# A four-layer convolution-and-attention kernel: block-0 maxima contracted over all 128 rows, and TensorE products of a constant at the opening and in the middle

## The chip, the cores and the metric

The kernel runs on the 8 cores of one Trainium2 chip. Each core computes one image of a batch of 8 and the cores exchange nothing. The metric is the device time of the slowest core in microseconds (us). Cores 0 to 3 lie on one die, cores 4 to 7 on the other.

## The reference

An image has 64 channels and 64 x 64 = 4096 pixels. Four layers run one after another on it, cut here to what matters:

```python
# layer 0: 1x1 convolutions on fake-quantised x, attention over pixels
xq = fq_act(x, s_in); q, k, v = conv1x1(xq, fq_weight(w)) + b        # 32 channels each
z  = softmax(q^T k) v;  x = fq_act(xq + conv1x1(fq_act(z, s_in), fq_weight(wp)) + bp, s_out)
# layer 1: softmax over exp(-|q_n - k_m|^2 / (2 sigma^2)), values v, 64 channels
x = x + reshape(softmax(exp(-dist2 / (2 sigma^2))) v)
# layer 2: two 3x3 convolutions of signs with scaled sign weights, PReLU between
out1 = prelu(x + 0.25 * signconv(sign(x + b11), w3) + b12, a1) + b13
x    = prelu(out1 + 0.25 * signconv(sign(out1 + b21), w_pw) + b22, a2) + b23
# layer 3: attention with 8-channel queries and keys, softmax over the other axis
beta = softmax(f^T g, axis=1);  x = gamma * (h beta) + x
```

Layers 0 and 3 need the greatest score of each query before its exponentials, since the softmax has to be shifted by it. This search for maxima is what the change works on.

## The kernel before

Queries go in 4 blocks of 1024 pixels, keys in 32 chunks of 128. An attention layer is 128 steps, one (block, chunk) each. In a step TensorE (PE) makes the scores (L1055), ScalarE (ACT) the exponentials (L893), PE the weighted values (L1084 in layer 0, L1108 in the others), and GpSimd (POOL), VectorE (DVE), DMA and PE share the sums of the exponentials. The work is laid out by hand over numbered slots: `lay(slot, kind, ...)` puts a task in a slot, and each engine walks the slots in order and issues its part of each task, PE in the slot itself, ACT and POOL one slot later, DVE two slots later. So the order on each engine is fixed by that table, and semaphores hold it together.

The maxima of blocks 1 to 3 of a layer are found while the block before is in its steps (L1197). Those of block 0 have nothing to run beside, neither in layer 0, at the opening of the program, nor in layer 3, behind the convolutions ("the middle"). For them the kernel uses `wide_maximum`: 32 pairs of PSUM banks per layer. For each pair PE makes one product into the first bank (the score against a nearer half of keys) and, into the second bank, the difference of two scores; ACT takes the positive part of the difference (L844), and DVE adds it to the first bank and reduces to a maximum (L1261). In layer 0 that is three products of 96 rows by 512 columns (L1177, L1178, L1179), where the stationary side is `q` or its negative `negated` and the moving side is `k`; in layer 3 it is two products of 64 rows (L1173 with `evens`, L1174 with `negated`), against `tile1`, which occupies half of `k`. `negated` lies in the buffer `zt`, `evens` in `unnorm`, and the trace shows them by these names. Three pairs of banks take turns, so pair i waits until DVE has read pair i-3.

Around them: `project` (L927) makes queries and keys of a block of pixels, `transposed_values` (L956) its values, `project_tiles` (L938 into a bank of its own, then L944 into `ps_m`) the layer-3 queries and keys, which ACT and DVE finish (L774, L776, L1392, L1395). After the 32 pairs of block 0, DVE takes the greatest (L1380), POOL splits it (L653, L655), and PE turns it into rows (L964) before the first scores. `warm(count)` makes `count` products of a zero buffer named `nothing`, 128 rows by 512 columns, whose result nobody reads: 12 at the opening, and 4 in each of two slots of the middle.

## Time and profile before

| | us |
|---|---|
| median of 3 runs | 843.7 (842.66 to 844.66) |
| the profiled execution, its own time | 840.8 |
| its span, slowest core (core 1) | 838.2 |
| spans of the other cores | 833.8 to 837.8 |
| PE busy on core 1 | 765.9 (91% of the span) |
| ACT, POOL, DVE busy | 603.3, 613.3, 502.4 |

The profile page is of core 1, one execution. A busy time says how long an engine had an instruction in work. Matmuls are pipelined, so two of them overlap in the trace, and the distance between two starts, not the duration of one, is what one costs in a row. PEclk is the clock that was granted to TensorE as a share of full speed: 1.0 is 2.4 GHz, 0.5 is 1.2 GHz, and a figure between them is a mean over a stretch with both. Times in the windows and timelines count from the start of the span of that core.

### The profile page before, as it was taken

The page shows a single profiled execution, that of the slowest core. Times are in us where ns is not written, and L with a number is a line of the kernel's source. Part 1 is how long each engine was busy: PE and PEld are TensorE (multiplying, and loading weights), DVE is VectorE, ACT ScalarE, POOL GpSimd, SP SyncE. Part 2 cuts the span into 40 slices and gives each one's busy share as a digit, 9 for nine tenths or more (in the row PEclk, how much of TensorE's full clock was granted, in tenths as well). Part 3 has the DMA queues.
Part 4 walks back from the last instruction along what each step waited for, and adds up shares of the span by engine and source line. Part 5 has one row for each costly group of instructions (what it writes and reads, how often), then busy time and mean ns, then how long its engine had stood idle before and what let it go on. Part 6 is the DMA issues. An engine that isn't in the chain of part 4 may idle for free.

```text
span 838.2 us, 13040 instructions; the slowest of 8 cores (833.8 to 838.2 us)
## 1 busy us (share of the span) xinstructions
PE 765.9 (91%) x4864; PEld 221.0 (26%) x4864; DVE 502.4 (60%) x735; ACT 603.3 (72%) x857; POOL 613.3 (73%) x415
## 2 busy tenths in 40 slices
PE   4789999999999899999999999767989989989997
PEld 1232333333333322222221221331222222222222
DVE  6777878768826664069230120357668888778372
ACT  1565666675687789999999999276646756657683
POOL 8606789779769876699799799460039888789595
PEclk9798999999999999999999999999569999999999
DMA  5102853935820000000000000000006818449142
GB/s 137 37 21 67 161 101 101 179 70 135 166 45 7 14 1 21 1 1 0 1 1 1 1 0 1 1 1 1 0 1 143 159 59 164 92 114 172 45 89 48
DMA packets 17630, 49.44 MB, mean 59 GB/s; under 512 B 3104, under 2 KB 5792, under 8 KB 17568
## 3 DMA queue, kind: packets, MB, share of 16 engines
q0 software_dynamic: 11520, 41.95, 24.3%
q1 hardware_dynamic: 6048, 6.67, 2.9%
q8 instruction: 38, 0.62, 0.3%
q14 instruction: 24, 0.20, 0.1%
HBM read 2.86 MB, written 1.05 MB: 5 GB/s over the span
## 4 chain that ended last, share of the span: by engine, by line
PE 65%; ACT 10%; issue 10%; DVE 8%; POOL 6%; DMA 1%; ACTq 0%; SPq 0%; DVEq 0%; POOLq 0%
PE ps_o L1108 21%; PE ps_s L1055 11%; PE ps_o L1084 8%; PE ps_m L1197 6%; POOL sum_p L694 4%; PE ps_s L1197 4%; ACT probs L868 3%; PE ps_d L1121 3%; ACT sim L888 2%; ACT probs L893 1%; PE ps_s L1173 1%; PE ps_s L1174 1%; DVE sim L1261 1%; PE ps_d L1150 1%; PE ps_d L956 1%
## 5 line engine op out<-in xcount | busy, mean ns | idle before, releaser
L694 POOL TENSOR_TENSOR sum_p<-sum_p,probs 128x1024 f32<-128x1024 f32 x171 | 429.0, 2509 | 36.9 <-ACT probs L893 17.6
L893 ACT ACTIVATE probs<-ps_s 128x512 f32<-128x512 f32 x512 | 277.0, 596 | 136.2 <-PE ps_s L1055 130.1
L1108 PE MATMUL ps_o<-probs,values 128*64 128x512 f32 x1024 | 280.0, 626 | 13.2 <-ACT probs L868 9.0
L1266 DVE TENSOR_REDUCE maxes<-ps_m 128x1 f32<-128x512 f32 x252 | 167.7, 685 | 32.4 <-PE ps_m L1197 28.9
L1055 PE MATMUL ps_s<-q,k 128*128 128x512 f16 x512 | 156.7, 387 | 4.2 <-ACT probs L893 2.9
L888 ACT ACTIVATE sim<-ps_s 128x1024 f32<-128x1024 f32 x128 | 130.2, 1093 | 6.9 <-PE ps_s L1055 6.7
L868 ACT ACTIVATE probs<-sim 128x2048 f32<-128x2048 f32 x64 | 126.9, 1982 | 1.6 <-PE ps_o L1108 1.5
L1266 DVE TENSOR_REDUCE maxes<-ps_s 128x1 f32<-128x512 f32 x132 | 90.7, 687 | 25.3 <-PE ps_s L1197 16.1
L1197 PE MATMUL ps_m<-k,q 96*128 96x512 f16 (+1 forms) x252 | 88.2, 399 | 3.3 <-DVE maxes L1266 2.8
L1084 PE MATMUL ps_o<-probs,values 128*32 128x256 f32 x1024 | 82.0, 392 | 0.3 <-ACT unnorm L755 0.3
L603 DVE COPY unnorm<-ps_o 128x512 f32<-128x512 f32 x4 | 2.8, 692 | 127.5 <-PE ps_d L1121 83.5
L1108 PEld LDWEIGHTS ps_o<-probs,values 128*64 128x64 f32 x1024 | 51.6, 136 | 100.8 <-issue 57.3
L714 POOL DMA_DIRECT2D sum_v<-probs x67 | 65.2, 982 | 17.6 <-ACT probs L893 13.0
L1055 PEld LDWEIGHTS ps_s<-q,k 128*128 128x128 f16 x512 | 37.2, 98 | 120.1 <-issue 44.6
L694 POOL TENSOR_TENSOR sum_p<-probs 128x1024 f32<-128x1024 f32 x12 | 29.3, 2443 | 51.6 <-ACT probs L893 35.6
L1515 DVE TENSOR_TENSOR sum_v<-sum_v,probs 128x1024 f32<-128x1024 f32 x26 | 51.0, 1960 | 24.4 <-ACT probs L893 15.9
L671 POOL TENSOR_SCALAR own<-own 128x8 f32<-128x8 f32 x8 | 3.9, 481 | 82.0 <-DVE own L1380 82.0
L1055 PE MATMUL ps_s<-k,q 32*128 32x512 f16 x256 | 51.9, 395 | 1.2 <-ACT probs L893 1.2
L1197 PE MATMUL ps_s<-k,q 96*128 96x512 f16 (+1 forms) x132 | 52.2, 395 | 0.6 <-DVE maxes L1266 0.4
L1197 PEld LDWEIGHTS ps_m<-k,q 96*128 96x128 f16 (+1 forms) x252 | 21.1, 95 | 75.5 <-DVE maxes L1266 65.2
L1261 DVE CUSTOM_DVE_ANT_0 sim<-ps_s,sim 128x512 f32<-128x512 f32 x44 | 30.1, 691 | 12.8 <-ACT sim L844 10.1
L844 ACT ACTIVATE sim<-ps_s 128x512 f32<-128x512 f32 x44 | 26.2, 597 | 13.8 <-PE ps_s L1179 7.6
(211 smaller groups left out, 735.1 us busy)
## 6 DMA issues: line engine op xcount, KB each, us to landing
sum_v<-probs POOLq DMA_DIRECT2D x80, 512.0 KB, 4.7
xin<-in_x SPq DMA_DIRECT2D x4, 256.0 KB, 7.4
out<-x SPq DMA_DIRECT2D x4, 256.0 KB, 3.5
q<-high SPq DMA_DIRECT2D x28, 32.0 KB, 1.9
k<-high SPq DMA_DIRECT2D x28, 32.0 KB, 1.9
x<-in_convn SPq DMA_DIRECT2D x1, 576.0 KB, 9.6
q<-low SPq DMA_DIRECT2D x14, 32.0 KB, 1.9
k<-low SPq DMA_DIRECT2D x14, 32.0 KB, 1.9
```

The lines of the kernel that those rows point to most:

```text
L694: tt(total[:, :], other, probs_of(L, g), ALU.add).then_inc(pool_sum[L], 1)
L714: pool.dma_start(total, probs_of(L, g), accum_op=ALU.add).then_inc(queue_sum[L][chain], 16)
L868: act.activation(probs[:, to:to + 2, :], sim[:, at:at + 2, :], ACT.Exp).then_inc(probs_ready[1], 1)
L888: act.activation(sim[:, g % 4, :], s_tile(g), ACT.Exp).then_inc(sim_ready, 1)
L893: act.activation(probs_of(L, g)[:, bank(t)], landing(score_bank(L, g, t)), ACT.Exp)\
L1055: mm = pe.matmul(ps_s[:, at, :], keys, queries, start=True, stop=True)
L1084: mm = pe.matmul(ps_o[D * a:D * (a + 1), col:col + width], left, right[:, a * width:(a + 1) * width], start=(c == 0 and n == 0), stop=(las ...
L1108: mm = pe.matmul(ps_o[half(t), :], values[L][:, c, :], probs_of(L, g)[:, bank(t)], start=(c == 0), stop=(c == CHUNKS - 1))
L1197: pe.matmul(landing(at), left, right, start=True, stop=True).then_inc(max_ready[L], 1)
L1261: dve.tensor_tensor_reduce(excess(i), landing(pair_banks(i)[0]), excess(i), 1.0, LEAST, ALU.add, ALU.max, maxes[:, at:at + 1]).then_inc(ma ...
L1266: dve.tensor_reduce(maxes[:, at:at + 1], landing(max_bank(L, i)), AX.X, ALU.max).then_inc(max_taken[L], 1)
L1515: tt(total, other, probs_of(L, g), ALU.add).then_inc(vector_sum[L], 1)
```

## The change

All three products of layer 0's block-0 maxima and both of layer 3's now take all 128 rows of their operands. The rows that were left out are made zero on the stationary side: DVE clears 32 rows of `q` and of `negated` at its start, POOL clears 64 more rows of `evens` in the middle, and DVE clears 64 rows of `negated` while it finishes the first layer-3 tiles. The constant buffer is renamed `filler` and holds ones. `warm` gets a bank as a second argument and is laid in more places: 12 products before and 12 behind the third `project` at the opening, 8 before layer 0's maxima are turned to rows, 8 between the two convolutions, 8 behind them, and 8 inside `project_tiles` for the second to fourth tile.

```diff
@@ lay_out_start
     for j, (slot, bank, at) in enumerate(((2, SPARE, 3), (2, SUMS, 5), (3, SPARE, 6), (4, SUMS, 7))):
+        if j == 2:
+            lay(slot, "warm", 12, 3)
         lay(slot, "qk", 0, j, bank)
         lay(at, "v", 0, j, None, MAX_BANK + j % 2)
+    lay(3, "warm", 12, 3)
     lay_out_wide_maxima(0, (4, 5, 6, 7))
@@ lay_out_middle
+    lay(m + 7, "warm", 8)
+    lay(m + 11, "warm", 8)
     for slot, j, bank in ((12, 0, SPARE), (13, 1, SUMS), (14, 2, SPARE), (15, 3, SUMS)):
         lay(m + slot, "tiles", j, bank)
@@ POOL
-            starts = [(nothing[:, :], 0.0), (ones[:, :], 1.0)]
+            starts = [(filler[:, :], 1.0), (ones[:, :], 1.0)]
@@ POOL, slot MIDDLE_WORK + 1
-                    pool.memset(evens[PARTS:P, :], 0.0).then_inc(negated_ready[3], 1)
+                    pool.memset(evens[PARTS:P, :], 0.0).then_inc(rows_cleared[3], 1)
+                    pool.wait_ge(rows_cleared[3], 1)
+                    pool.memset(evens[0:2 * D, :], 0.0).then_inc(rows_cleared[3], 1)
+                    pool.wait_ge(rows_cleared[3], 2)
@@ PE
-            def warm(count):
-
-                into(MAX_BANK + 1)
+            def warm(count, at=MAX_BANK + 1):
+
+                into(at)
                 for _ in range(count):
-                    pe.matmul(landing(MAX_BANK + 1), nothing[:, 0:P], nothing[:, :], start=True, stop=True)
+                    pe.matmul(landing(at), filler[:, 0:P], filler[:, :], start=True, stop=True)
@@ project_tiles, between its two groups of products
+                if j:
+                    warm(8, j)
@@ wide_maximum
-                    pe.wait_ge(negated_ready[L], 4 if L == 3 else 1)
+                    pe.wait_ge(negated_ready[L], {0: 1, 3: 4}[L])
+                    pe.wait_ge(rows_cleared[L], 2)
                 if L == 3:
-                    pe.matmul(landing(first), evens[half(1), queries], tile1[half(1), bank(keys)], start=True, stop=True)
-                    mm = pe.matmul(landing(second), negated[half(1), queries], tile1[half(1), bank(keys)], start=True, stop=True)
+                    pe.matmul(landing(first), evens[:, queries], tile1[:, bank(keys)], start=True, stop=True)
+                    mm = pe.matmul(landing(second), negated[:, queries], tile1[:, bank(keys)], start=True, stop=True)
                 else:
-                    own, nearer, farther = q[L][0:PARTS, queries], k[L][0:PARTS, pixels(keys, 0)], k[L][0:PARTS, pixels(keys, 1)]
+                    own, nearer, farther = q[L][:, queries], k[L][:, pixels(keys, 0)], k[L][:, pixels(keys, 1)]
                     pe.matmul(landing(second), own, farther, start=True, stop=False)
                     pe.matmul(landing(first), own, nearer, start=True, stop=True)
-                    mm = pe.matmul(landing(second), negated[0:PARTS, queries], nearer, start=False, stop=True)
+                    mm = pe.matmul(landing(second), negated[:, queries], nearer, start=False, stop=True)
@@ PE, where the maxima become rows
+                    if L == 0 and j == 0:
+                        warm(8, SUMS)
                     pe.wait_ge(own_ready[L], j + 1)
@@ DVE, first instructions
             def prepare():
+                dve.memset(q[0][PARTS:P, 0:BLOCK], 0.0).then_inc(rows_cleared[0], 1)
+                dve.memset(negated[PARTS:P, :], 0.0).then_inc(rows_cleared[0], 1)
@@ finish_tiles, j == 0
                     dve.wait_ge(tile_ready, 2)
+                    dve.memset(negated[0:2 * D, :], 0.0).then_inc(negated_ready[3], 1)
```

The order on TensorE at the opening, before. `ps_d<-xq,wall` is a `project`, `ps_m<-wall,xq` a `transposed_values`, the rows with `k` are the products of the maxima:

```order
L920 MATMUL ps_m<-nothing 128x512 x12
L927 MATMUL ps_d<-xq,wall 64x512 x2
L927 MATMUL ps_o<-xq,wall 64x512 x2
L956 MATMUL ps_m<-wall,xq 128x64 x4
L927 MATMUL ps_d<-xq,wall 64x512 x2
L1177 MATMUL ps_s<-k,q 128x512
```

And in the changed kernel, whose line numbers are 9 to 12 higher:

```order
L929 MATMUL ps_m<-filler 128x512 x12
L936 MATMUL ps_d<-xq,wall 64x512 x2
L936 MATMUL ps_o<-xq,wall 64x512 x2
L967 MATMUL ps_m<-wall,xq 128x64 x4
L929 MATMUL ps_s<-filler 128x512 x12
L936 MATMUL ps_d<-xq,wall 64x512 x2
L929 MATMUL ps_s<-filler 128x512 x12
L1189 MATMUL ps_s<-k,q 128x512
```

Nothing is reordered there; 24 products stand in front of the first maximum, 12 of them also in front of the third `project`.

The order on TensorE in the middle, before, from the convolutions (`padded,conv_w`) over the tiles (`x,wall`) to the first layer-3 maximum (`k,unnorm`):

```order
L989 MATMUL ps_s<-padded,conv_w 64x512 x96
L938 MATMUL ps_d<-x,wall 32x512 x4
L944 MATMUL ps_m<-x,wall 128x512 x2
L938 MATMUL ps_o<-x,wall 32x512 x4
L944 MATMUL ps_m<-x,wall 128x512 x2
L938 MATMUL ps_d<-x,wall 32x512 x4
```

And in the changed kernel (the tiles go on in the same way up to the fourth):

```order
L1000 MATMUL ps_s<-padded,conv_w 64x512 x48
L929 MATMUL ps_m<-filler 128x512 x8
L1000 MATMUL ps_s<-padded,conv_w 64x512 x48
L929 MATMUL ps_m<-filler 128x512 x8
L947 MATMUL ps_d<-x,wall 32x512 x4
L955 MATMUL ps_m<-x,wall 128x512 x2
L947 MATMUL ps_o<-x,wall 32x512 x4
L929 MATMUL ps_s<-filler 128x512 x8
L955 MATMUL ps_m<-x,wall 128x512 x2
L947 MATMUL ps_d<-x,wall 32x512 x4
```

The 96 products of the convolutions are parted in two halves by 8 products, 8 more stand in front of the first tile, and 8 between the two groups of each later tile.

## Rows read from the trace of the kernel before

**Rows 1.** The page of core 1: TensorE's clock in 40 slices of the span.
```profile
PEclk9798999999999999999999999999569999999999
```
**Rows 2.** Windows of core 1; columns: stretch, length, busy by engine, clock, DMA.
```profile
30.00:35.00 5.00, 4.99 (x15) 1.65 (x14) 2.79 (x8) 2.53 (x6) 4.46 (x11) 0.61 0.21 54
...
28.00:33.00 5.00, 4.94 (x12) 1.71 (x13) 2.14 (x6) 1.79 (x3) 4.18 (x14) 0.50 0.17 46
35.00:50.00 15.00, 13.76 (x62) 5.07 (x63) 12.54 (x35) 11.13 (x19) 1.48 (x1) 1.00 0.16 40
587.00:612.00 25.00, 24.89 (x60) 5.99 (x58) 17.78 (x53) 15.93 (x27) 0.00 (x0) 0.50 0.00 0
582.00:586.00 4.00, 3.26 (x15) 0.98 (x13) 3.18 (x7) 3.46 (x7) 0.00 (x0) 1.00 0.00 0
```
**Rows 3.** Timeline, core 1, PE, layer-3 maxima: start, us, instruction, idle before.
```profile
582.45 0.39 PE L1173 MATMUL ps_s<-k,unnorm 64*128 64x512 f16 x1
...
583.96 0.39 PE L1173 MATMUL ps_m<-k,unnorm 64*128 64x512 f16 x1 [0.48 <-DVE q L1395]
...
586.18 0.37 PE L1173 MATMUL ps_m<-k,unnorm 64*128 64x512 f16 x1 [0.31 <-DVE maxes L1261]
...
611.10 0.58 PE L1173 MATMUL ps_s<-k,unnorm 64*128 64x512 f16 x1
```
**Rows 4.** Timeline of core 7, PE: the first and the twelfth pair of the same maxima.
```profile
582.04 0.39 PE L1173 MATMUL ps_s<-k,unnorm 64*128 64x512 f16 x1
...
590.85 0.37 PE L1173 MATMUL ps_m<-k,unnorm 64*128 64x512 f16 x1 [0.76 <-ACT sim L844]
```
**Rows 5.** Timeline of core 1, PE, the opening.
```profile
9.77 4.52 PE L920 MATMUL ps_m<-nothing 128*128 128x512 f16 x12
...
20.07 1.15 PE L956 MATMUL ps_m<-wall,xq 128*128 128x64 f32 x8
...
28.06 0.59 PE L1177 MATMUL ps_s<-k,q 96*128 96x512 f16 x1 [4.16 <-DVE zt L1350]
```
**Rows 6.** Timeline of core 2, PE, the opening: the same places.
```profile
20.22 1.97 PE L956 MATMUL ps_m<-wall,xq 128*128 128x64 f32 x8
...
25.89 0.61 PE L1177 MATMUL ps_s<-k,q 96*128 96x512 f16 x1
```
**Rows 7.** Timeline of core 1, PE: layer-0 maxima, two pairs that lie three apart.
```profile
40.03 0.38 PE L1177 MATMUL ps_m<-k,q 96*128 96x512 f16 x1 [0.33 <-DVE maxes L1261]
...
42.46 0.38 PE L1177 MATMUL ps_m<-k,q 96*128 96x512 f16 x1 [0.33 <-DVE maxes L1261]
```
**Rows 8.** Windows of core 1, the end of layer 0's maxima and the first steps.
```profile
50.00:58.00 8.00, 6.47 (x27) 2.77 (x25) 3.83 (x13) 3.44 (x7) 0.00 (x0) 0.79 0.02 5
...
63.00:72.00 9.00, 7.49 (x32) 2.39 (x33) 5.16 (x8) 4.43 (x8) 2.99 (x4) 0.62 0.01 2
```
**Rows 9.** Windows of core 2 and core 0: the opening, then the first steps.
```profile
25.00:30.00 5.00, 5.00 (x15) 1.51 (x12) 2.04 (x5) 1.97 (x4) 4.54 (x7) 0.53 0.20 50
...
63.00:72.00 9.00, 7.79 (x44) 2.70 (x45) 6.28 (x10) 5.51 (x10) 3.05 (x3) 0.81 0.01 2
```
**Rows 10.** Timeline of core 1, PE: maxima turned to rows, in layer 0 and in layer 3.
```profile
64.02 0.41 PE L964 MATMUL ps_d<-ident,own_parts 128*32 128x128 f16 x8 [1.97 <-POOL own_parts L655]
...
614.83 0.62 PE L964 MATMUL ps_m<-ident,own_parts 128*32 128x128 f16 x8 [2.72 <-POOL own_parts L655]
```
**Rows 11.** Timeline of core 1, PE: second convolution, then the third and fourth tile.
```profile
558.99 4.48 PE L989 MATMUL ps_s<-padded,conv_w 128*64 128x512 bf16 x24 [4.24 <-ACT padded L755]
...
576.64 1.13 PE L944 MATMUL ps_m<-x,wall 64*128 64x512 f32 x4 [0.66 <-DVE q L1395]
...
580.30 1.13 PE L944 MATMUL ps_m<-x,wall 64*128 64x512 f32 x4 [1.54 <-DVE q L1395]
```
**Rows 12.** Timeline of core 1: POOL's clearing of `evens`, and its next work.
```profile
539.19 0.95 POOL L733 MEMSET unnorm<- 32x1024 f16 x1 [9.04 <-DVE tab L1494]
...
542.04 8.26 POOL L543 TENSOR_SCALAR padded<-x,vec 64x512 bf16<-64x512 f32 x4 [1.91 <-DVE x L1460]
```

More of the change, by code:

```diff
@@ L357, in program @@
         ident = sb("ident", [P, P], F16)
-        nothing = sb("nothing", [P, HALF], F16)
+        filler = sb("filler", [P, HALF], F16)
         high = sb("high", [P, 2, HALF], F16)
@@ L507, in program @@
         negated_ready = sems("negated_ready", (0, 3))
+        rows_cleared = sems("rows_cleared", (0, 3))
         excess_ready = sems("excess_ready", (0, 3))
```

## The prediction

> **What bounds the kernel now.** I read the page first [rows 1]: TensorE's clock is weak in two places, in the first four slices (0.7 in the second) and in the two slices from 587 to 629 us, at 0.5 and 0.6. PE is the busiest engine nearly everywhere, so a slow clock there is time on the path. Then the windows of those places [rows 2]. From 587 to 612 us, 25 us long, PE has an instruction in work for 24.89 us and still has 0.50 of its clock. These are layer 3's block-0 maxima, products of 64 rows. A few us earlier, 582 to 586, the same products ran at 1.00. At the opening, 28 to 33, products of 96 rows start at 0.50 with PE as busy (4.94 of 5.00), but there the clock comes back: 35 to 50 is at 1.00 throughout, with PE no busier than in the 25 us. So being busy does not raise the clock by itself; what sets the two places apart is the number of rows, 96 against 64. That is the reading on which everything rests.
>
> The timeline of the maxima gives the prices. At full clock three pairs of layer 3 take 586.18 - 583.96 = 2.22 us, 0.74 a pair [rows 3]; there PE waits for DVE's read of three pairs before, so the ring PE, ACT, DVE sets the pace. At half clock the whole of it, first to last pair, took 611.10 - 582.45 = 28.65 us [rows 3]. In layer 0 three pairs at full clock take 42.46 - 40.03 = 2.43, 0.81 a pair [rows 7]; at half clock 12 products fill 5 us [rows 2], 0.42 each, three to a pair, 1.28. A 512-column product is thus 0.42 us at 1.2 GHz and half, 0.21, at 2.4.
>
> **The change part by part.** I work on core 1, the slowest, and then ask which core is the slowest afterwards.
>
> (a) Layer 3's maxima at 128 rows. Rows do not lengthen a product. Layer 0's pair is three products of 96 rows in 0.81 us, and the clock stayed at 2.4 GHz beside it for 15 us [rows 2]. Layer 3's pair is two products of 64 rows in 0.74 us, less than half of that work, and the clock fell to 1.2 and stayed there. Two products of 128 rows in 0.74 us are within a few per cent of layer 0's pair. I take it that the clock stays up. Zeros count too: the 12 opening products have only zeros and took 4.52 us [rows 5], less than 12 x 0.42 = 5.1 and more than 2.6, so the clock rose during them. New length: 31 x 0.74 = 22.9, plus the delay by the values' product that lies between: core 7, whose clock held there, took 590.85 - 582.04 = 8.81 for 11 intervals instead of 8.14 [rows 4], so 0.7. Sum 23.6, against 28.65: -5.05, and -0.35 for the last pair's own product on the way to DVE. **-5.4**. Bounds: 0 (clock falls as before) to -6.
>
> (b) Behind it PE sits 2.72 us until the rows [rows 10], and the first steps are thin (32 rows). I expect the clock to fall there and to come back as late as now; only the time until it falls is gained, **-0.7** (0 to -3).
>
> (c) Opening. On core 1 the first maximum waits for `negated` at 28.06, 4.16 us after PE's last work [rows 5]. Values end at 21.2; then 12 products (2.6), the project (1.1, as the x4 of rows 11), 12 more (2.6): 27.5, still in front of 28.06. So the products are hidden, PE has no gap, and the maxima start at full clock. Now the clock is low until 33.9 (0.61 over 30 to 35 is 3.9 us low and 1.1 high) [rows 2], 5.8 us or 4.5 pairs of 1.28; at 0.81 they save **-2.1**. Core 2 is another matter: its values' product took 1.97 instead of 1.15 [rows 6], so its clock was down before the constant's products begin at 22.2. They start at 0.42 each, and I take the clock back after some 4 us of them, sooner than after core 1's 5.8 us of 96-row products: 12 end at 26.8, project 27.9, 12 more 30.5. Its first maximum moves from 25.89 to 30.5, +4.6, less what low clock costs now, 3 pairs x 0.47 up to 29.7 (0.53 over 25 to 30) [rows 9]: **+3.2**. Bounds for a core: -2.5 to +5.
>
> (d) The later low stretch of layer 0's maxima: 50 to 58 at 0.79 [rows 8] is 2 x 0.21 x 8 = 3.4 us low, costing (1 - 0.81/1.28) of it, 1.25. Wider products carry a third more rows across the gap of PE there. **-1.25** on core 1; -2.5 on core 2 and its like, with 6.8 us low.
>
> (e) 8 products before the rows: 1.7 us in an idle 1.97 [rows 10], hidden at full clock; at half clock 3.4, so +1.4. They keep the clock up into the first steps: 63 to 72 is at 0.62, or 6.8 us low, on core 1, at 0.81 and 44 instead of 32 products on core 0 [rows 8, 9]. Halving would give at most 3.4; DVE's reductions of the maxima bind as well. **-1.6** (0 to -3.4).
>
> (f) 8 between the convolutions, in an idle 4.24 [rows 11]: hidden. The gap left is 2.5, and in about half of the cores the clock should survive: **-0.4**.
>
> (g) 8 in front of the first tile: PE had no gap there, so they delay it by 1.7; I take half of it, 0.9, since ACT is still at the second convolution's joins then. Inside the tiles a period is 580.30 - 576.64 = 3.66 now, in which PE waits 1.54 for DVE [rows 11]; 8 products need 1.7, so PE binds by 0.2 in each of two periods. The period before is at low clock now (PE waits only 0.66), which gives back some 0.25. **+1.05** on core 1; bounds -1 to +5.7, three times 3.4 - 1.54, if the products run at 0.42.
>
> (h) Clearing. On POOL one more clearing of 1024 columns, 0.95, in an idle 1.91 in front of its next work [rows 12]: hidden; without that cover +0.95. On DVE no clearing of this kind is in the trace; by POOL's row each is 0 to 0.95. The two at the start lie before DVE has any input; the one in the tiles delays only work that waits for ACT anyway. 0, at most +0.5. For a price of its own: the Trainium skill, VectorE: DVE Perf Modes (Zero memsets can be issued as uint32), says that a memset takes one cycle an element and can be issued over 4-byte elements; by it 1024 fp16 columns would be about 0.5 us, an estimate, and the sum would be the same. No run here shows it yet.
>
> **Sum.** Core 1: -5.4 - 0.7 - 2.1 - 1.25 - 1.6 - 0.4 + 1.05 = -10.4, span 827.8. Core 2, from 837.3: +3.2 - 2.5 - 1.6 for layer 0 (-0.9), +0.1 in the middle, -5.4 - 0.7: -6.9, 830.4. Core 1's and core 2's openings differ by chance, and a cold one like core 2's among eight is likelier than not, so I take 830.4: -7.8 from 838.2. In the profiled execution's own time 840.8 - 7.8 = 833.0, which is 0.9907 of it; the median of the runs, 843.7, lies 2.9 above that execution, and 0.9907 of it is **835.9**. The gain is not lost later: behind these stages each core runs through layers at PE's pace.
>
> **The rivals.**
> 1. The 128-row maxima of layer 3 hold the clock only in part. For: they are a little less work in a time than layer 0's pair, and no row shows this case. Against: at half clock they fill PE whole, with all rows, more than the 96-row products that brought the clock back at the opening. Half of (a) and (b) goes: 835.9 + 3.1 = 839.
> 2. Rows are not what decides. For: nothing in the trace but the lack of a third case. Then (a), (b) and (d) are nothing and the added products alone act: 835.9 + 5.4 + 0.7 + 0.4 = 842.4.
> The Trainium skill, TensorE: Matmul & The Clock Gate (HAM oscillation), ties the clock to how busy PE has been and wants idle gaps closed; by that rule the 25 us without a gap should already be at 2.4 GHz and widening buys nothing. The trace disagrees: 24.89 of 25.00 us busy at 0.50 [rows 2].
> 3. Slower: the constant's products stand in front of real work in PE's queue and run at 1.2 GHz. The place is the tiles: 8 x 0.42 = 3.4 against a gap of 1.54, +1.9 on three tiles, +3.4 for the 8 ahead of them, +1.4 at layer 0's rows, +3 at the opening: +13 at worst, against a gain that is then only (a) and half of the rest, -7: 850; half of the delays, 847, is what I take. It decides if the clock is low when they start and does not rise within the 8. Against: they are the densest work PE has, and the tiles before them ran at 1.00 on most of the span.
> 4. The change does what it says, but the cores wait elsewhere: DVE or ACT set the pace of the maxima and of the first steps already. Against: at half clock pairs wait for PE. About 843.5.
> 5. No core has a cold opening: core 1's -10.4 and its like, its 0.9876 of 843.7: 833.3.
>
> **How the numbers follow.** Forecast 835.9 with its own range 833 to 839: 0.60. Rival 1 0.12, rival 2 0.05, rival 3 0.06, rival 4 0.05, rival 5 0.12. A measurement of this kernel can tell 0.2%, 1.7 us, from no change. Faster than 842.0 are the forecast, rivals 5 and 1 and the near side of 2 (0.02): 0.86; within 0.2% the rest of 2 and rival 4: 0.08; slower 0.06. Leaving out rivals 2, 3 and 4 and a little at the low end, the range is 831.5 to 841.5.
>
> **What would show it.** PEclk at 1.00 through layer 3's maxima, first to last pair in 23 to 25 us (a); the clock low again within a few us of the rows in layer 3 (b); the first maximum of layer 0 at full clock, at 26 to 28 us on most cores and near 30 on one or two (c); no low stretch from 62 to 72 us (e); a tile period of 3.8 to 3.9 us in which PE does not wait (g). Wrong would be: half clock in the maxima with 128 rows, constant's products 0.42 us apart in the tiles, or a first maximum late on all cores.

## The result, and the profile after

The changed kernel takes 835.1 us (median of three runs, 833.21 to 836.46) beside 843.3 for the kernel before on the same chip: a ratio of 0.9899, 95% interval 0.987 to 0.9928. Timed again later, it gave 0.9907 (0.9881 to 0.9934). The forecast time was 835.9 us, the forecast ratio 0.9907. Some executions, whatever the kernel, are disturbed and last tens of us longer (one of the changed kernel's four took 908 us, and with it the median would be 835.8); they are left out here and in the table below.

The profiled execution took 836.5 us. First the spans, four of the eight cores (core, span, mean clock):

```profile
core 1: 832.2 us, clock 0.982
core 2: 823.1 us, clock 0.992
...
core 5: 833.1 us, clock 0.982
...
core 7: 834.3 us, clock 0.977
```

The mean clock, 0.95 to 0.96 before, is 0.98 to 0.99. The slowest core is now core 7, and the spans lie 11 us apart instead of 4. Its page, whose PEclk line answers to [rows 1]:

```profile
PE 766.9 (92%) x4936; PEld 224.2 (27%) x4936; DVE 501.7 (60%) x738; ACT 603.4 (72%) x857; POOL 614.1 (74%) x416
...
PEclk8899999999999999999999999999969999999999
```

Of the two weak slices at 587 to 629 us one is left (0.6), and later: it is no longer in layer 3's maxima, but behind them. The windows of core 7 answer to [rows 2] (stretch, length, busy time of PE, PEld, DVE, ACT, POOL, clock, DMA share, GB/s):

```profile
16.00:26.00 10.00, 9.49 (x26) 3.98 (x27) 8.18 (x12) 4.17 (x7) 9.29 (x11) 0.50 0.05 13
...
582.00:603.00 21.00, 16.86 (x65) 4.55 (x64) 17.71 (x57) 16.68 (x30) 0.00 (x0) 1.00 0.00 1
603.00:606.00 3.00, 0.28 (x2) 0.03 (x1) 1.94 (x7) 0.82 (x2) 0.64 (x3) 1.00 0.00 0
606.00:620.00 14.00, 13.34 (x50) 4.06 (x50) 8.23 (x13) 5.82 (x11) 7.19 (x4) 0.51 0.00 1
```

The 128-row maxima run at 1.00 from one end to the other, with PE in work for 16.86 of 21.00 us, while the 64-row ones sat at 0.50 with 24.89 of 25.00. Behind them PE does almost nothing for 3 us, and then the clock is low for 14. The opening of the same core is the cold one that the forecast described (PE timeline: start, us, instruction, idle before), beside [rows 5, 6]:

```profile
20.12 1.97 PE L967 MATMUL ps_m<-wall,xq 128*128 128x64 f32 x8
21.88 4.80 PE L929 MATMUL ps_s<-filler 128*128 128x512 f16 x12
26.61 1.07 PE L936 MATMUL ps_d<-xq,wall 64*64 64x512 f32 x4
27.61 2.76 PE L929 MATMUL ps_s<-filler 128*128 128x512 f16 x12
30.21 0.38 PE L1189 MATMUL ps_s<-k,q 128*128 128x512 f16 x1
```

The values' product takes 1.97 us, the first twelve products of the constant 4.80, the second twelve 2.76, and the first maximum stands at 30.21; 30.5 was forecast. The tiles (PE timeline of core 7, beside [rows 11]):

```profile
567.59 1.90 PE L929 MATMUL ps_s<-filler 128*128 128x512 f16 x8
569.42 1.13 PE L955 MATMUL ps_m<-x,wall 64*128 64x512 f32 x4
570.48 1.06 PE L947 MATMUL ps_d<-x,wall 64*32 64x512 f32 x8
571.48 1.90 PE L929 MATMUL ps_s<-filler 128*128 128x512 f16 x8
573.31 1.13 PE L955 MATMUL ps_m<-x,wall 64*128 64x512 f32 x4
```

A period is 573.31 - 569.42 = 3.89 us, and no row has an idle time: PE is the bound there. The clearing on DVE is one row of its timeline:

```profile
569.31 0.48 DVE L1414 MEMSET zt<- 64x512 uint32 x1 [0.16 <-DVE q L1411]
```

It takes 0.48 us. The Trainium skill, VectorE: DVE Perf Modes (Zero memsets can be issued as uint32), from which the forecast estimated about 0.5 us for 1024 fp16 columns, agrees with this row.

**The new loss.** From the 17th score of layer 3 to the end of the core, the kernel before takes 192.7 us (mean over the cores) and the changed one 195.3, though the change edits nothing there. From the 17th score to the first of the next query block it is 25.3 us on every core before, and 25.7 to 28.2 now. On core 1 the place looks like this (timelines of POOL, DVE, PE and ACT put together):

```profile
636.38 1.64 POOL L720 DMA_DIRECT2D sum_v<-probs  x1
639.08 0.85 POOL L720 DMA_DIRECT2D sum_v<-probs  x1 [1.06 <-ACT probs L902]
643.84 0.87 POOL L720 DMA_DIRECT2D sum_v<-probs  x1 [1.52 <-DMA sum_v<-probs]
...
653.85 0.22 DVE L1396 TENSOR_REDUCE own<-maxes 128x8 f32<-128x64 f32 x1
655.97 0.96 POOL L677 TENSOR_SCALAR own<-own 128x8 f32<-128x8 f32 x1
...
657.67 0.41 PE L975 MATMUL ps_m<-ident,own_parts 128*32 128x128 f16 x8 [1.73 <-POOL own_parts L661]
660.98 1.09 ACT L902 ACTIVATE probs<-ps_s 128x512 f32<-128x512 f32 x2 [3.99 <-PE ps_s L1066]
```

POOL issues a transfer that adds probabilities to `sum_v` every 3 us. The one of 643.84 has to wait 1.52 us for an earlier one, and POOL's queue is late from there on. It begins its work on the next block's own maxima 655.97 - 653.85 = 2.12 us behind DVE's reduction, where 0.7 us is usual (0.73 on the same core of e8 below), the rows follow, and ACT, which has just run short of scores, waits 3.99 us. The DMA view of the same core from 636.3 to 643.8 shows what ran beside the transfer of 636.38:

```profile
q0 software_dynamic: 361, 1.34, 95.3%
q8 instruction: 1, 0.02, 1.4%
q14 instruction: 1, 0.01, 0.3%
...
sum_v<-probs POOLq DMA_DIRECT2D x2, 512.0 KB, 7.0
```

The loss is largest, 2.3 to 2.9 us, on cores 1, 3, 5 and 7, whose first steps are the latest and whose spans are the longest, so that it weighs more in the time of the slowest core than in the mean.

### The profile page after: what moved, and what is told of

Same layout as the page of the kernel before. It is cut to its first block, busy times and chain, and to the rows that moved or that the text cites. A ratio compares the mean times of both kernels' runs of the same rounds, so it can differ in the third digit from the quotient of the medians.

```text
span 834.3 us, 13188 instructions; the slowest of 8 cores (823.1 to 834.3 us)
## 1 busy us (share of the span) xinstructions
PE 766.9 (92%) x4936; PEld 224.2 (27%) x4936; DVE 501.7 (60%) x738; ACT 603.4 (72%) x857; POOL 614.1 (74%) x416
## 3 DMA queue, kind: packets, MB, share of 16 engines
HBM read 2.86 MB, written 1.05 MB: 5 GB/s over the span
## 4 chain that ended last, share of the span: by engine, by line
PE 62%; issue 11%; ACT 10%; POOL 8%; DVE 7%; DMA 1%; ACTq 0%; DVEq 0%; POOLq 0%; SPq 0%
PE ps_o L1119 20%; PE ps_s L1066 10%; PE ps_o L1095 8%; PE ps_m L1209 6%; POOL sum_p L700 5%; ACT probs L877 4%; PE ps_s L1209 3%; PE ps_d L1132 3%; ACT sim L897 2%; PE ps_s L929 2%; DVE sim L1275 1%; ACT sim L853 1%; ACT probs L902 1%; DVE maxes L1280 1%; PE ps_d L967 1%
## 5 line engine op out<-in xcount | busy, mean ns | idle before, releaser
L1119 PE MATMUL ps_o<-probs,values 128*64 128x512 f32 x1024 | 282.0, 630 | 13.9 <-ACT probs L877 9.6
L720 POOL DMA_DIRECT2D sum_v<-probs x67 | 67.3, 1013 | 18.2 <-ACT probs L902 12.5
L700 POOL TENSOR_TENSOR sum_p<-probs 128x1024 f32<-128x1024 f32 x12 | 29.3, 2444 | 50.6 <-ACT probs L902 35.4
L1532 DVE TENSOR_TENSOR sum_v<-sum_v,probs 128x1024 f32<-128x1024 f32 x26 | 50.9, 1957 | 24.6 <-ACT probs L902 15.9
L1095 PEld LDWEIGHTS ps_o<-probs,values 128*32 128x32 f32 x1024 | 20.3, 108 | 52.6 <-issue 38.8
```

The lines of the kernel that those rows point to most:

```text
L700: tt(total[:, :], other, probs_of(L, g), ALU.add).then_inc(pool_sum[L], 1)
L720: pool.dma_start(total, probs_of(L, g), accum_op=ALU.add).then_inc(queue_sum[L][chain], 16)
L1095: mm = pe.matmul(ps_o[D * a:D * (a + 1), col:col + width], left, right[:, a * width:(a + 1) * width], start=(c == 0 and n == 0), stop=(las ...
L1119: mm = pe.matmul(ps_o[half(t), :], values[L][:, c, :], probs_of(L, g)[:, bank(t)], start=(c == 0), stop=(c == CHUNKS - 1))
L1532: tt(total, other, probs_of(L, g), ALU.add).then_inc(vector_sum[L], 1)
```

## The experiments

All edits are to the changed kernel unless said otherwise, and all ratios are to the kernel before, on the same chip. The runs were made on several chips, so kernels are compared by their ratios. The distances are read from the traces of all eight cores; the column "L3 maxima" counts to the end of the last product, "conv. to first L3 maximum" from the end of the second convolution. In the expectations of e1 to e4 "scores 16 to 32" was counted to the first score of the next block (25.3 us before), in those of the other runs to the last of the same block (23.4 us before).

| run | median, us | ratio (95%) | L3 maxima, us | conv. to first L3 maximum | rows to 9th score | 17th score to next block | 17th score to end, mean |
|---|---|---|---|---|---|---|---|
| before (profiled) | 843.3 | 1 | 27.1 to 29.8 | 15.1 to 18.8 | 17.7 to 19.9 | 25.3 | 192.7 |
| changed | 835.1 | 0.9899 (.9870-.9928) | 24.0 | 16.5 | 17.9 to 19.8 | 25.7 to 28.2 | 195.3 |
| e1 products only | 841.1 | 0.9977 (.9961-.9992) | 27.2 to 29.8 | 16.6 | 18.8 to 19.8 | 25.8 to 29.3 | 195.6 |
| e2 width only | 835.7 | 0.9911 (.9890-.9932) | 24.0 | 15.6 to 18.7 | 18.3 to 19.8 | 25.3 | 191.3 |
| e3 no tile products | 830.6 | 0.9854 (.9828-.9879) | 24.0 | 15.3 to 18.7 | 18.3 to 19.8 | 25.3 | 193.3 |
| e4 filled layer 3 | 831.7 | 0.9870 (.9847-.9894) | 24.0 | 16.5 | 16.7 | 25.8 to 28.2 | 195.3 |
| e7 small tile products | 831.8 | 0.9861 (.9838-.9884) | 24.0 | 15.3 to 15.7 | 18.3 to 18.7 | 26.0 to 27.6 | 195.3 |
| e8 changed, shifted | 831.1 | 0.9856 (.9835-.9878) | 24.0 | 16.5 | 17.9 to 19.8 | 25.3 | 192.5 |
| e5b fuller opening | 829.2 | 0.9828 (.9806-.9850) | 24.0 | 15.9 to 18.7 | 17.1 to 19.8 | 25.3 to 25.6 | 192.6 |
| e9 all | 829.0 | 0.9830 (.9808-.9851) | 24.0 | 15.5 to 16.3 | 16.7 | 25.8 to 27.5 | 193.4 |
| e14 changed again | 834.9 | 0.9907 (.9881-.9934) | 24.0 | 16.5 | 17.9 to 19.8 | 25.9 to 28.1 | 195.8 |
| e12 before, shifted | 844.1 | 1.0021 (1.0006-1.0037) | 27.1 to 29.8 | 15.6 to 18.8 | 17.7 to 19.9 | 26.1 to 29.4 | 194.7 |
| e13 constant 0.0 | 834.7 | 0.9906 (.9871-.9940) | 24.0 | 16.5 | 17.9 to 19.8 | 25.9 to 28.3 | 195.7 |
| e11 all, fewer small | 830.1 | 0.9849 (.9822-.9876) | 24.0 | 15.6 to 18.7 | 16.7 | 25.9 to 27.6 | 193.6 |

**e1, the products without the width.**

```diff
-                    pe.matmul(landing(first), evens[:, queries], tile1[:, bank(keys)], start=True, stop=True)
+                    pe.matmul(landing(first), evens[half(1), queries], tile1[half(1), bank(keys)], start=True, stop=True)
...
-                    own, nearer, farther = q[L][:, queries], k[L][:, pixels(keys, 0)], k[L][:, pixels(keys, 1)]
+                    own, nearer, farther = q[L][0:PARTS, queries], k[L][0:PARTS, pixels(keys, 0)], k[L][0:PARTS, pixels(keys, 1)]
```

> The changed kernel with the maxima contracted over 96 rows in the first layer and 64 in the last again; all added products and clearing stay. Theory A (the rows hold the clock): the maxima of the last layer run at a granted clock of 0.50 again and take 28 to 30 us instead of 24.0, the clock comes back as late behind them as in the kernel before, and those of the first layer lose some of their gain; 840 to 841.5 us. Theory B (the added products ahead of the phase hold the clock, the rows do nothing): the maxima stay at 24.0 us and 1.00, and the time is that of the changed kernel, 835 to 837 us.

841.1 us, ratio 0.9977: theory A. Two windows of its core 0, columns as above, the head of the maxima and the rest:

```profile
574.00:577.00 3.00, 2.39 (x9) 0.45 (x7) 2.80 (x6) 2.47 (x5) 0.00 (x0) 0.96 0.00 0
577.00:603.00 26.00, 25.55 (x63) 6.30 (x62) 18.87 (x55) 16.64 (x29) 0.00 (x0) 0.50 0.00 1
```

The added products bring the clock to the maxima at full speed, and 64 rows lose it there. With PE busy for 25.55 of 26.00 us it stays at 0.50. So the rows decide; where between 64 and 128 rows the limit lies in this place is not shown. The rule of the Trainium skill that stood against this (TensorE: Matmul & The Clock Gate, HAM oscillation: the clock follows how busy PE is, so close its idle gaps) would have these 26 us at full speed and the changed kernel's 21 us, busy for 16.86, no faster; the traces say the opposite at this place. For the 3 us of near idleness ahead of 606 on core 7 the rule and the trace agree. The later loss is in this kernel too, whose instructions are as many as the changed kernel's: the packet lies 32 to 34 us behind the first score, and 195.6 us pass from the 17th score to the end.

**e2, the width without the products.**

```diff
-            lay(slot, "warm", 12, 3)
...
-    lay(3, "warm", 12, 3)
...
-    lay(m + 7, "warm", 8)
-    lay(m + 11, "warm", 8)
...
-                    warm(8, j)
...
-                        warm(8, SUMS)
```

> The changed kernel without any of the added products: maxima over 128 rows and the clearing alone. Theory A (the rows bring the gain, the products give and take about as much): the maxima of the last layer take 24.0 us at 1.00 if the clock is up when they begin, the distance from the convolution to the first of them is 15.5 us again (1.0 less), the opening loses some 2 us and the first layer's first steps 1.6; 835 to 838 us. Theory B (the products are needed for the clock to be up when the maxima begin): the last layer's maxima start at 0.50 and take 26 us or more, 838 to 841 us.

835.7 us, 0.9911: theory A, and as much gain as the whole change. The maxima take 24.0 us on all cores though nothing is done ahead of them. The products' own effects are there too: without them layer 0's first to ninth score takes 13.9 to 14.3 us instead of 12.1, and layer 0's maxima 30.8 to 33.1 instead of 29.7 to 31.0. What hides this gain of the products in the total is the last column: 191.3 us here, with the packet at 22 to 24 us, against 195.3. My price of 1.0 us for the tiles held only on five cores; on three (4, 5 and 7) the clock fell inside the tiles, and the convolution stands 18.7 us ahead of the first maximum.

**e3, no products in the tiles.**

```diff
-    lay(m + 11, "warm", 8)
...
-                if j:
-                    warm(8, j)
```

> The changed kernel without the 8 products in each of three tiles and the 8 behind the convolutions' middle. Theory A (they cost 1 us of TensorE's own time and the 128 rows hold the clock without them): convolution to first maximum 15.5 us, maxima 24.0 us at 1.00, 834.5 to 835.5 us. Theory B (they keep the clock through the tiles): a stretch at 0.50 lies in the tiles or at the head of the maxima, 24.0 us become 25 to 27, and the time is 836 to 838 us.

830.6 us, 0.9854, where I had expected 834.5 to 835.5 at best: neither theory had this. On the way to the maxima six cores behave as theory A says (15.3 to 16.0 us) and two as theory B (18.7). Core 2 is one of these (its windows, the tiles and then the maxima):

```profile
565.00:579.00 14.00, 11.55 (x36) 3.58 (x37) 8.01 (x11) 5.37 (x7) 0.00 (x0) 0.52 0.00 0
579.00:603.00 24.00, 19.05 (x74) 5.29 (x73) 19.83 (x60) 18.72 (x33) 0.00 (x0) 1.00 0.00 1
```

So the tile products do what they are for, and on the average of the cores 16.5 us with them is 16.5 without. The gain lies elsewhere: the 17th score stands 25.3 us ahead of the next block on every core, as in the kernel before. Something that these 32 products cost appears 60 us behind them. The packets lie at 14 to 15 and 38 to 39 us here; the transfers issued at 35 to 37 us take 5.9 to 6.4, and still nothing is lost at the block's end.

**e4, the gaps of layer 3's first steps filled.**

```diff
-                    if L == 0 and j == 0:
-                        warm(8, SUMS)
+                    if j == 0:
+                        warm(8 if L == 0 else 12, SUMS)
...
+for _slot, _count in ((-2, 4), (-1, 2), (0, 4), (1, 4)):
+    lay(START[3] + _slot, "warm", _count, SUMS)
```

> The changed kernel with 12 more products of the constant ahead of the last layer's first rows and 4, 2, 4 and 4 in the slots around its first step, where TensorE waits now. Theory A (the clock that falls behind the last layer's maxima delays its first steps, on the cores where it comes back late also the sums of GpSimd at the end of its first block): no stretch at 0.50 of 10 to 14 us behind the maxima, first steps 1 to 2 us shorter on cores 1, 3, 5 and 7, and scores 16 to 32 in 25.6 to 26.2 us on every core instead of 27.6 to 28.2 on those four; 831 to 833 us. Theory B (the loss at the end of the block comes from a sum or a transfer that does not depend on the clock): the low stretch goes, the loss of 1.5 to 2.5 us stays, 835 to 836 us. Theory C: the products stand in the way of work that would have run, 837 us or more.

831.7 us, in the range of theory A, but for half of its reasons. Core 1 behind the maxima (window, then PE timeline):

```profile
602.00:620.00 18.00, 17.61 (x102) 6.45 (x100) 12.73 (x24) 8.20 (x16) 9.52 (x7) 1.00 0.00 1
```
```profile
602.64 2.75 PE L931 MATMUL ps_o<-filler 128*128 128x512 f16 x12 [0.28 <-ACT sim L855]
605.32 0.41 PE L977 MATMUL ps_m<-ident,own_parts 128*32 128x128 f16 x8
605.66 1.04 PE L931 MATMUL ps_o<-filler 128*128 128x512 f16 x4
```

The low stretch is gone, and from the rows to the ninth score it is 16.7 us on every core instead of 17.9 to 19.8: the loss behind the maxima is the clock's, 2.2 us on the mean. The loss at the block's end stays on all cores (25.8 to 28.2), as theory B had it; the packet, now at 27 us, meets a transfer issued at 24.7 us, which takes 5.9 to 6.8. These are two losses, and theory A had joined them.

**e7, tile products of 8 columns.** The instructions stay, their time goes.

```diff
+            def small(count, at=MAX_BANK + 1):
+                into(at)
+                for _ in range(count):
+                    pe.matmul(landing(at)[:, 0:8], filler[:, 0:P], filler[:, 0:8], start=True, stop=True)
...
-    lay(m + 11, "warm", 8)
+    lay(m + 11, "small", 8)
...
-                    warm(8, j)
+                    small(8, j)
```

> The changed kernel with the 24 products in the tiles and the 8 behind the convolutions' middle cut to 8 columns each: as many instructions of TensorE as in the changed kernel, but hardly any of their time. Theory F (the number of instructions matters: it moves the moment at which TensorE's next stretch of code is brought in, by the queue named instruction, onto GpSimd's summing transfers at the end of the last layer's first block): the 16 KB packet lies 31 to 35 us behind the last layer's first score as in the changed kernel, a summing transfer issued there takes 6.3 us or more instead of 5.4, scores 16 to 32 take 24 to 26 us, the convolution to the first maximum 15.5 to 16 us, and the time is 832.5 to 834.5 us. Theory T (their time matters: they shift TensorE against GpSimd): scores 16 to 32 take 23.4 us as without them, packet or no packet, and the time is 830 to 831.5 us.

831.8 us. The time is a little under the range of theory F, the mechanism is F's: the packet lies 32 to 33 us behind the first score, the transfer that it meets takes 6.6 to 7.2 us, and the stretch is 26.0 to 27.6 us. From the 17th score to the end it is 195.3 us, exactly the changed kernel's, with products that take next to no time. Theory T is out.

**e8, the changed kernel with 56 small products between the convolutions.**

```diff
     lay(m + 7, "warm", 8)
+    lay(m + 7, "small", 56)
```

> The changed kernel with all its products and 56 more of 8 columns between the two convolutions, where TensorE waits. Theory F: the 16 KB packet moves from 32 to 34 us behind the last layer's first score to 20 to 23 us, where it lay in the kernel before; no summing transfer of the first block's end takes over 6 us, scores 16 to 32 take 23.4 us on every core; 832.5 to 834 us. Theory T: the products in the tiles still stand, scores 16 to 32 take 24 to 26 us, 835.5 to 837 us.

831.1 us, 0.9856: more work than the changed kernel, and by the ratios some 4 us faster, which is also faster than the 832.5 to 834 us that theory F expected. The packet lies at 21.5 to 23.6 us. POOL's timeline on core 1 at the place where the changed kernel waited, and the DMA view from 638.2 to 643.9:

```profile
638.24 1.64 POOL L721 DMA_DIRECT2D sum_v<-probs  x1
640.95 0.85 POOL L721 DMA_DIRECT2D sum_v<-probs  x1 [1.06 <-ACT probs L903]
643.96 1.06 POOL L721 DMA_DIRECT2D sum_v<-probs  x1
```
```profile
q0 software_dynamic: 277, 1.00, 94.1%
q14 instruction: 1, 0.01, 0.4%
...
sum_v<-probs POOLq DMA_DIRECT2D x2, 512.0 KB, 5.4
```

Between the second and the third issue lie 643.96 - 640.95 = 3.01 us instead of 643.84 - 639.08 = 4.76, there is no wait for a transfer, and no packet of q8, only the small one of q14, which is in both. All cores take 25.3 us and the end comes 192.5 us behind the 17th score. The profiled execution had four cold openings (first maximum at 30.0 to 30.8), more than the changed kernel's; even so the mean span is 826.9 against 829.1.

**e5b, the tiles' products out and the opening filled.**

```diff
-            warm(12)
+            warm(18)
...
+        if j == 1:
+            lay(slot, "warm", 4, 3)
```

> The changed kernel without the tiles' products, with 18 instead of 12 products before the first projection and 4 more between the first and the second. Theory A (the slow stretch at 16 to 26 us on one or two cores of a run, which makes the slowest core, comes from TensorE's pauses there): the first maximum stands at 28.5 us or earlier on all cores (29.2 and 30.2 on the latest core of the two kernels seen), 829 to 830.5 us. Theory B (the opening is late by the loads of x on these cores, whatever TensorE does): first maxima still reach 29 us on some core, 830.6 us or more.

829.2 us, 0.9828. The first maximum stands at 26.4 to 27.7 us on all eight cores, as theory A says; in e9 and e11, with the same opening, at 26.0 to 27.8. In the eight profiled executions with the change's opening it was at 29.0 or later on ten of 64 cores. Core 4's opening:

```profile
10.23 6.84 PE L930 MATMUL ps_m<-filler 128*128 128x512 f16 x18
17.00 1.08 PE L937 MATMUL ps_d<-xq,wall 64*64 64x512 f32 x4
18.01 1.04 PE L930 MATMUL ps_s<-filler 128*128 128x512 f16 x4
...
19.98 1.10 PE L966 MATMUL ps_m<-wall,xq 128*128 128x64 f32 x8
```

PE has no pause, and the values' product takes 1.10 us instead of 1.97. The packet is at 34 to 36 us, and still only 25.3 to 25.6 are spent: the transfer that it meets (6.4 to 6.6 us on cores 1, 3 and 6) is one later in the chain, and POOL issues the eleventh transfer of the block 28.1 to 28.5 us behind the ninth score, against 28.5 to 29.4 in the changed kernel and 27.8 to 27.9 in e8. So the loss depends on which transfer the packet meets; e3 shows the same.

**e9, everything together.** e3, e4 and e5b, and 50 small products between the convolutions.

> The version that the findings so far point to: 128 rows, no products in the tiles, 12 products ahead of the last layer's first rows and 14 around its first step, the fuller opening, and 50 products of 8 columns between the convolutions that move the packet of code to 19 to 23 us behind the last layer's first score. If both the clock behind the maxima (2 to 3 us) and the packet's place count: rows to ninth score 16.7 us, scores 16 to 32 in 23.4 us, 826 to 828 us. If the filled steps only move the loss on: 829 to 831 us.

829.0 us, 0.9830, at the near edge of the second expectation. From the rows to the ninth score it is 16.7, the packets lie at 20 and 42 us, but the last stretch is 25.8 to 27.5. Transfers at 18.9 and 40.0 us now take 5.9 and 6.8 us (core 1). That POOL's chain of sums has less slack now that the first steps are 2 us faster would explain the rest; it is argued, not shown. The mean span is the lowest of all, 823.5, but core 6 with 827.6 sets the time. It is as fast as e5b, no faster; both beat the changed kernel.

**e14, the changed kernel again.**

> The changed kernel itself, timed again so that the other runs of this call have it on the same chip beside them. A ratio to the kernel before of 0.988 to 0.991; in its profile the 16 KB packet of TensorE's code 31 to 35 us behind the last layer's first score and scores 16 to 32 in 23.7 to 26 us on every core.

834.9 us, 0.9907, as expected in all points. The intervals of e3, e8, e5b, e9 and e11 end below the lower end of this one, 0.9881, though that of e3 only just; those of e4 and e7 reach just above it.

**e12, the kernel before with 65 small products between its convolutions.**

```diff
+    lay(m + 7, "small", 65)
     for slot, j, bank in ((12, 0, SPARE), (13, 1, SUMS), (14, 2, SPARE), (15, 3, SUMS)):
```

> The kernel before with 65 products of 8 columns between the two convolutions, where TensorE waits 4 us, and nothing else. Theory F (the place of the packet of code alone costs time): the packet moves from 21 to 30 to 35 us behind the last layer's first score, a summing transfer takes 6.3 us or more, scores 16 to 32 take 24 to 26 us instead of 23.4, and the kernel is 0.5 to 2.5 us slower than before. Theory N (the loss at the block's end needs something else of the change): scores 16 to 32 stay at 23.4 us and the time within 0.5 us.

844.1 us, 1.0021 (1.0006 to 1.0037): slower, by about 1.8 us, with nothing of the change in it. The packets are at 10 to 14 and 31.3 to 33.6 us, where they were at 21 to 23 and 46 to 48: with more instructions ahead of it, each comes earlier. POOL on core 1, the kernel before first, then e12, at the same three transfers:

```profile
645.76 1.64 POOL L714 DMA_DIRECT2D sum_v<-probs  x1
648.30 0.85 POOL L714 DMA_DIRECT2D sum_v<-probs  x1 [0.89 <-ACT probs L893]
...
651.48 0.89 POOL L714 DMA_DIRECT2D sum_v<-probs  x1
```
```profile
650.75 1.63 POOL L715 DMA_DIRECT2D sum_v<-probs  x1
653.27 0.85 POOL L715 DMA_DIRECT2D sum_v<-probs  x1 [0.89 <-ACT probs L894]
...
657.92 0.87 POOL L715 DMA_DIRECT2D sum_v<-probs  x1 [1.40 <-DMA sum_v<-probs]
```

3.18 us become 4.65, with the wait for the transfer (6.9 us to land) that the changed kernel has too. Theory F is shown from the other side: the place of the code's packet makes every core lose 0.7 to 4.1 us at the block's end, and the kernel about 0.2% in all. A part of the total may be chance: three cores here, and one before, lost the clock in the tiles (18.8 us). Over all the kernels that leave layer 3's first steps alone the picture is the same: with the packet at 21 to 24 us (before, e2, e8) every core takes 25.3 us, with the packet at 31 to 35 (changed, e1, e7, e12, e13, e14) it is 25.7 to 29.4; later, at 34 to 39 (e5b, e3), it is 25.3 to 25.6 again. The traces of all cores also give the price of a meeting: the sixth transfer of the block takes 4.6 to 5.5 us (mean 5.2) where no such packet falls in it and 5.4 to 7.4 (mean 6.6) where one does.

**e13, a constant of 0.0.**

```diff
-            starts = [(filler[:, :], 1.0), (ones[:, :], 1.0)]
+            starts = [(filler[:, :], 0.0), (ones[:, :], 1.0)]
```

> The changed kernel with a constant of 0.0 instead of 1.0 in all added and old products of the constant. Theory A (what is multiplied doesn't matter for the clock): the low stretches lie where they lie in the changed kernel, none in the last layer's maxima, and the time is that of the changed kernel within 1 us. Theory B (only products of ones count): the opening and the convolutions' middle show the low stretches of the kernel before, scores 1 to 9 of the first layer take 13 to 14.6 us instead of 12.1, and the time is 838 us or more.

834.7 us, 0.9906, beside e14's 0.9907. The first nine scores of layer 0 take 12.1 us, layer 3's maxima 24.0: theory A. What is multiplied makes no difference here.

**e11, e9 with 24 small products.**

> The fullest version (128 rows, no products in the tiles, filled rows and first steps of the last layer, filled opening) with 24 instead of 50 products of 8 columns between the convolutions: the packet of code moves from 19.7 and 42.3 to 22 and 45 us behind the last layer's first score. Theory F: the transfers that took 6 us and more at 40 to 43 us are out of the way of the block's end, scores 16 to 32 take 23.4 to 23.9 us instead of 23.9 to 24.3, 828 to 829 us. Theory P (with the first steps filled GpSimd's chain of sums is itself the limit): scores 16 to 32 stay at 24.0 us, 829 to 830 us.

830.1 us, and scores 16 to 32 take 24.0 to 24.6 us, as theory P said. But this does not decide between the two: the packets are at 25 to 26 and 49 to 50 us, 4 us beyond what I had worked out, and the transfers issued at 21.8 and 24.7 us take 6.1 to 6.7 us. No kernel with filled first steps was run with the packet out of the way, so whether 23.4 can be had there stays open. Three cores (0, 2 and 3) lost the clock in the tiles (18.7 us) and set the time; without the tiles' products that stays a matter of chance.

## Why the prediction was right, and where it was not

The ratio came out as forecast (0.9899 and 0.9907, forecast 0.9907), and so did the sign and the reading on which it rested. But two steps missed, by 2.6 and 3.4 us on core 1, and others were better than forecast. The profiled pair shows it: core 2, the forecast's cold core, was to go from 837.3 to 830.4; the cold core after, core 7, has 834.3.

- (a) Layer 3's maxima, -5.4: measured 29.7 to 24.0, -5.7, on seven cores and 27.1 to 24.0 on the eighth. Right; e1 and e2 show that it is the rows.
- (b) Behind them, -0.7, "the clock to fall there and to come back as late as now": **this step failed.** The clock does fall, but with the rows to the ninth score at 17.9 to 19.8 us it gave +1.9 on core 1 and +0.4 on the mean. The bounds, 0 to -3, had no loss in them. Before, the clock was low already and came back 9.5 us behind the rows on core 1; now it falls later, and on four cores comes back 13.9 us behind them. That it falls later is no gain if the work that needs it comes at the same distance. e4 shows the whole price: filling the 3 us is worth 1.2 to 3.1 us a core.
- (c) Opening. The first maximum was to stay at 28 on a warm core and be at 30.5 on a cold one: 28.4 and 30.2. Right. That one of eight cores would be cold held in this execution; over the eight with this opening it was none to four.
- (c, d) Layer 0's maxima on core 1, 2.1 and 1.25 together: 33.2 to 29.7, -3.5. On the cold core 34.2 to 29.7, -4.5, where 1.4 (in the opening's +3.2) and 2.5 were forecast.
- (e) -1.6: the first to the ninth score of layer 0 went from 14.4 to 12.1 on core 1, -2.3, under-sized by 0.7.
- (f) -0.4: start of the first convolution to the end of the second, 19.3 to 18.5 on core 1, -0.8.
- (g) +1.05, a tile period of 3.8 to 3.9 without a wait: +0.9 on core 1 and 3.89. Right in time. What was not in it is that 32 products are also 64 instructions (a load and a product each).
- (h) 0, at most +0.5: 0.48 us for a clearing on DVE, and two clearings of 0.95 on POOL with 0.98 us of idle time still behind them (core 1). Hidden.
- "The gain is not lost later: behind these stages each core runs through layers at PE's pace": **this step failed,** by 2.6 us on the mean of the cores (192.7 to 195.3 from the 17th score on), 3.4 on core 1. It asked only which engine is busiest, and left out that POOL's chain of transfers decides when the next block's rows come, and what TensorE's code does to them.

On core 1 the sum is 838.2 - 832.2 = 6.0 where 10.4 were forecast: (b) missed by 1.9 + 0.7 = 2.6 and the later loss took 3.4, and (a), (e) and (f) gave 1.4 above their price.

Why the time still came out: the terms before layer 3's steps were under-sized by 1 to 2 us in total, and the forecast took the cold core for all executions, while the medians hold executions of both kinds. The profiled execution before (840.8) was 2.5 us faster than the median of 843.3 and the one after (836.5) 1.4 slower than that of 835.1, so that this pair shows only 4.3 us of the 8.2 between the medians. The forecast for the profiled execution's own time, 833.0, was 3.5 us too good. That the median came within 1 us of the forecast is therefore in part luck: misses of 2.6 and 3.4 us were made up by terms sized too small and by which executions were profiled.

Of the rivals, 1 is out by the clock of 1.00 through the maxima, 2 by e1, 4 by the maxima's 24.0 us instead of 29.7; 3, products at 1.2 GHz in the tiles, by the rows of 1.90 us for eight; 5, no cold opening, is out for the profiled execution, whose slowest core was the cold one. Three of the prediction's own sums do not come out. Rival 3's 847 is not "half of the delays": 843.7 + 6.5 - 7 is 843.2, which is no slower kernel at all. Rival 2 prices (d) at 0.4 where (d) itself says 1.25 to 2.5, so that it should have read 843 to 845; e1, the run that comes nearest to it, gave 841.1. And the upper bound of (g), three times 3.4 - 1.54, is 5.6 and not 5.7.

Open is the small rest behind the first block of layer 3: in single cores a low stretch near 680 to 690 and near 740 us comes with some 1 to 3 us more to the end, and in others not, in all kernels. No run was made for it.
## What to carry to other kernels

Where TensorE is slow though it has no gap, look at the rows of its products as well as at its busy time: zeros in unused rows cost nothing that a row of these traces shows, and brought the clock from 0.50 to 1.00 for 24 us. Products of a constant are worth most where a real gap lies ahead of dense work (the 3 us behind the maxima, the opening), and little where the work is dense already. And count instructions as well as time: when a change adds some and a place far behind it gets slower, look in the DMA view for the instruction queue's packets beside a chain of transfers that has no slack, and try the same kernel with a few dozen tiny instructions more.

## What the runs showed of the hardware that was not expected

- A constant of 0.0 and one of 1.0 gave the same clock and the same time.
